# First-layer modulation weights in two transfers, a new order of VectorE's first groups, and moved output biases on GpSimd

## The chip, the cores and the metric

The kernel runs on the 8 cores of one Trainium2 chip. Cores 0 to 3 work on the first batch entry, cores 4 to 7 on the second. Each core computes the whole first layer for its batch entry (2048 tokens) and its own quarter of the tokens in the second layer. The time is that of the slowest core, in microseconds on the device, as the median of several executions. The five engines of a core are TensorE (PE), VectorE (DVE), ScalarE (ACT), GpSimd (POOL) and SyncE (SP), which here only issues transfers. Each engine runs its own list of instructions in order and waits on semaphores for the others.

## The reference, cut to what matters

Two layers of a network with adaptive normalisation, x of 2 x 2048 x 128 in f32:

```
mod = silu(c) @ wmod           -> sa, ca, ga, sb, cb, gb, each 128 wide
h   = layernorm(x) * (1 + ca) + sa
x   = x + ga * attention_block(h)      # layer 0: norm, causal linear attention, output + o_b, norm, gelu FFN
h   = layernorm(x) * (1 + cb) + sb
x   = x + gb * mixture_of_experts(h)
```

The gates ga and gb are pushed away from zero (absolute value at least 0.25, sign kept). The attention block adds its input h to its output before its own second norm; that input is held in `H1` and the output bias `o_b` is added to it. The second layer has the same frame with another attention and another mixture of experts.

## The kernel before, in words

The 2048 tokens lie in 16 tiles of 128, in 4 groups of 4 tiles. Every engine's list of calls is written out by hand, group by group. The change touches only the first 50 us.

**SyncE** issues, in this order: `c`, the whole of `wmod0` (128 x 768), group 0 of x, the packed weights `first` (projection weights, biases), groups 1 to 3 of x, `second`, the expert weights `w1` in four parts, and then, once both modulation products are done (`s_modp` at 2), `wmod1`. `s_wm` counts the landing of `c` and `wmod0`.

**TensorE** waits for `s_wm` at 32 and for the row of silu(c) that VectorE spreads (`CROW`), then makes the six modulation rows in two products, 512 columns into bank 2 and 256 into bank 6. Each f32 product counts as two instructions in the trace. Then come the product of value and output weights (L1459, L1460), and per group the turning of the normalised tiles, projection, key turning, scores, key-value products (L1524), attention, and from 49 us on the widening (L1569) and narrowing (L1580) of the feed-forward part.

**ScalarE** copies the modulation rows out of the banks (`modulation`, L698 to L706), takes `VO` and `VOB`, and normalises a group for the second norm (L689) when GpSimd has made its scale and shift.

**VectorE** per group: `first` takes the statistics of x (L951, L960) and the variance (L965). `centred` computes (x - mean) * (1 + ca) (L986) and needs the scale row from ScalarE. `shifted` multiplies with the reciprocal root and adds sa (L995), then takes the statistics of the result for the second norm, called a2. The order of calls before was first 0, centred 0, first 1, shifted 0, centred 1, first 2, shifted 1, centred 2, shifted 2, then valued 0, features 0 (L1016), first 3, columns (L1004 and L1006, three modulation columns and one product of 128x1), key-value states 0 (L1033, L1036), masked scores 0, centred 3 and so on. `attended` (from L1049) needs the output bias of its group.

**GpSimd** makes every reciprocal root, as a power of -0.5 on 128x4 elements (L578); for a2 the negative mean times the root follows (L586). Its names for the first norm of the block's input and the one behind it are a1 and a2; b and c are the later ones. In the same queue stand the gates (L592 to L599), `output_bias` (`H1` += o_b, 128x512, L606) and `joined` (`H1` * ga, then X += it, L613 and L616). An instruction that waits holds everything behind it in this queue.

Of the kernel before, what the change touches and what calls it, by code (L numbers as in the profile page):

```python
# [21 lines left out]
P = 128  # L22
# [120 lines left out]
def build(nc, d, out):  # L143
    with ExitStack() as ctx:
# [21 lines left out]
        CROW = sb("CROW", [P, 2, P])  # L166
# [354 lines left out]
        def _(sp):  # L521
            sp.dma_start(CT[:, :], d["c"]).then_inc(s_wm, 16)
            sp.dma_start(WMOD[:, :], d["wmod0"]).then_inc(s_wm, 16)
            for g in range(GROUPS):
                src = d["x"][GW * g:GW * (g + 1), :].rearrange("(t p) d -> p t d", p=P)
                sp.dma_start(X[:, gs(g), :], src).then_inc(s_xg[g], 16)
                if g == 0:
                    sp.dma_start(FIRST[:, :], d["first"]).then_inc(s_w, 16)
            sp.dma_start(SECOND[:, :], d["second"]).then_inc(s_second, 16)
            for q in range(4):  # L530
                e = slice(q * E0 // 4, (q + 1) * E0 // 4)
                sp.dma_start(W1[:, e, :], d["w1"][:, e, :]).then_inc(s_w1, 16)
            sp.wait_ge(s_modp, 2)
            sp.dma_start(WMOD[:, :], d["wmod1"]).then_inc(s_wmod1, 16)
# [29 lines left out]
        def _(pool):  # L564
# [36 lines left out]
            def output_bias(g):  # L601

                pool.wait_ge(LNS["a2"]["z"], ln_count("a2", g))
                if g == 0:
                    pool.wait_ge(s_w, 16)
                pool.tensor_tensor(H1[:, gs(g), :], H1[:, gs(g), :], across(OB[:, :]), ALU.add).then_inc(s_h1o, 1)  # L606
# [10 lines left out]

            rsqrt("a1", 0)
            rsqrt("a1", 1)
            rsqrt("a2", 0, True)  # L620
            rsqrt("a1", 2)
            rsqrt("a2", 1, True)
            gates(MOD, 0)
            rsqrt("a2", 2, True)
            output_bias(0)
            output_bias(1)
            rsqrt("a1", 3)
            rsqrt("a2", 3, True)
            rsqrt("b", 0)
            joined(0)  # L630
            output_bias(2)
            rsqrt("b", 1)
# [49 lines left out]
        def _(act):  # L682
# [10 lines left out]
            def modulation(MOD, layer):  # L693

                row = lambda part: BANK[((2, 6), (6, 7))[layer][part // 4]][:, P * (part % 4):P * (part % 4 + 1)]
                size = SIGNS[layer][:, 2:4, :]
                act.wait_ge(s_modp, 2 * layer + 1)
                act.activation(MOD[:, SA, :], row(SA), ACT.Copy)  # L698
                act.activation(MOD[:, CA, :], row(CA), ACT.Identity, bias=1.0).then_inc(s_mod, 1)
                act.activation(MOD[:, GA, :], row(GA), ACT.Copy)  # L700
                act.activation(MOD[:, SB, :], row(SB), ACT.Copy)
                act.activation(size[:, 0, :], row(GA), ACT.Abs)
                act.wait_ge(s_modp, 2 * layer + 2)
                act.activation(MOD[:, CB, :], row(CB), ACT.Identity, bias=1.0)
                act.activation(MOD[:, GB, :], row(GB), ACT.Copy)
                act.activation(size[:, 1, :], row(GB), ACT.Abs).then_inc(s_gates, 1)  # L706
# [220 lines left out]
        def _(dve):  # L927
# [146 lines left out]
            first(0)  # L1074
            centred(0)
            first(1)
            shifted(0)
            centred(1)
            first(2)
            shifted(1)  # L1080
            centred(2)
# [365 lines left out]
        def _(pe):  # L1447
            pe.wait_ge(s_const, 3)
            pe.wait_ge(s_wm, 32)
            pe.wait_ge(s_crow, 2)  # L1450
# [4 lines left out]

            modulate(0, (BANK[2], BANK[6]))
            pe.wait_ge(s_w, 16)
# [197 lines left out]
            expert_input(2)  # L1655
            pe.wait_ge(s_wmod1, 16)
            pe.wait_ge(s_x2, GROUPS)
# [333 lines left out]
```

## Time and profile before

| | |
|---|---|
| Median of 3 executions | 303.45 us (302.97 to 304.84) |
| The profiled execution's own time | 304.68 us |
| Span of its slowest core (core 5) | 303.0 us; all cores 299.4 to 303.0 |
| TensorE products busy | 241.4 us, 80% of the span |
| VectorE busy | 204.4 us, 67% |
| ScalarE busy | 154.1 us, 51% |
| GpSimd busy | 90.3 us, 30% |
| Chain that ended last | TensorE 41%, VectorE 32%, ScalarE 10%, DMA 5%, GpSimd 4% |

The span runs from a core's first to its last instruction; the execution's own time is a little longer. A busy share is an average over stages with different limits: in the first 40 us VectorE is busy nearly throughout while TensorE waits for it, and from 49 to 88 us it is the reverse. The chain follows back from the last instruction to whatever released each step.

### The profile page before, as it was taken

The page shows a single profiled execution, that of the slowest core. Times are in us where ns is not written, and L with a number is a line of the kernel's source. Part 1 is how long each engine was busy: PE and PEld are TensorE (multiplying, and loading weights), DVE is VectorE, ACT ScalarE, POOL GpSimd, SP SyncE. Part 2 cuts the span into 40 slices and gives each one's busy share as a digit, 9 for nine tenths or more (in the row PEclk, how much of TensorE's full clock was granted, in tenths as well). Part 3 has the DMA queues.
Part 4 walks back from the last instruction along what each step waited for, and adds up shares of the span by engine and source line. Part 5 has one row for each costly group of instructions (what it writes and reads, how often), then busy time and mean ns, then how long its engine had stood idle before and what let it go on. Part 6 is the DMA issues. An engine that isn't in the chain of part 4 may idle for free.

```text
span 302.9 us, 5007 instructions; the slowest of 8 cores (299.4 to 303.0 us)
## 1 busy us (share of the span) xinstructions
PE 241.4 (80%) x1740; PEld 158.9 (52%) x1740; DVE 204.4 (67%) x638; ACT 154.1 (51%) x286; POOL 90.3 (30%) x105
## 2 busy tenths in 40 slices
PE   0339989999995889807687698687799999999983
PEld 0117645654441448705586523232467888677761
DVE  1799987497464430498765768789448777877773
ACT  3337357335544412025758688888335546555550
POOL 6249143643411420032210045586520000500000
PEclk9955999999998999855555759999968999999996
DMA  6999920007039920170000004744300650000001
GB/s 143 255 329 342 325 84 2 2 0 277 1 105 340 316 76 4 58 167 3 0 0 1 2 0 106 183 126 115 101 2 2 138 138 4 0 0 0 0 2 35
DMA packets 9288, 28.67 MB, mean 95 GB/s; under 512 B 1128, under 2 KB 3624, under 8 KB 8240
## 3 DMA queue, kind: packets, MB, share of 16 engines
q1 hardware_dynamic: 9264, 28.36, 31.5%
q8 instruction: 14, 0.23, 0.3%
q14 instruction: 10, 0.08, 0.1%
HBM read 28.08 MB, written 0.28 MB: 94 GB/s over the span
## 4 chain that ended last, share of the span: by engine, by line
PE 41%; DVE 32%; ACT 10%; issue 5%; DMA 5%; POOL 4%; SPq 1%; DVEq 0%; ACTq 0%; POOLq 0%
PE pair L1895 6%; PE pair L1569 5%; DVE STATS L951 5%; PE pair L1580 5%; PE pair L1906 4%; DVE PROB L1399 4%; DMA X<-in_x 3%; ACT HPART L911 3%; PE pair L1826 3%; DVE PROB L1296 3%; DVE HPART L1393 2%; PE pair L1724 2%; PE pair L1708 2%; DVE MV L960 2%; POOL RSTD L578 2%
## 5 line engine op out<-in xcount | busy, mean ns | idle before, releaser
L666 POOL TENSOR_TENSOR WPART<-WG,WPART 128x512 fp32r<-128x512 f32 x24 | 31.1, 1322 | 69.2 <-ACT WPART L922 36.5
L1895 PE MATMUL pair<-FTPART,WPART 128*128 128x512 f32 x192 | 50.9, 404 | 0.4 <-DVE RL L1350 0.4
L578 POOL TENSOR_TENSOR RSTD<-VAR,HALF 128x4 f32<-128x4 f32 x25 | 26.4, 1057 | 68.2 <-DVE VAR L965 68.2
L1895 PEld LDWEIGHTS pair<-FTPART,WPART 128*128 128x128 f32 x192 | 37.6, 196 | 8.7 <-issue 0.4
L911 ACT ACTIVATE HPART<-PROB 128x512 fp32r<-128x512 f32 x32 | 20.3, 634 | 32.8 <-DVE PROB L1399 32.8
L886 ACT ACTIVATE PROB<-pair 128x1024 f32<-128x1024 f32 x34 | 32.4, 1029 | 6.1 <-PE pair L1826 4.4
L1393 DVE TENSOR_TENSOR HPART<-PROB,HPART 128x512 fp32r<-128x512 f32 x32 | 23.3, 728 | 16.2 <-ACT HPART L911 15.4
L1906 PE MATMUL pair<-HPART,WPART 128*128 128x512 f32 x96 | 28.7, 408 | 3.6 <-DVE HPART L1393 3.3
L1296 DVE TENSOR_TENSOR PROB<-PROB,MASK 128x128 f32<-128x128 f32 (+1 forms) x34 | 22.2, 675 | 6.2 <-ACT PROB L886 6.1
L1826 PE MATMUL pair<-PROB,VQ 128*32 128x512 f32 (+15 forms) x256 | 19.7, 421 | 6.9 <-DVE PROB L1296 6.8
L1399 DVE TENSOR_TENSOR PROB<-pair,PROB 128x512 f32<-128x512 f32 x32 | 21.9, 683 | 2.6 <-PE pair L1895 2.6
L1906 PEld LDWEIGHTS pair<-HPART,WPART 128*128 128x128 f32 x96 | 17.7, 192 | 9.8 <-DVE HPART L1393 6.6
L916 ACT ACTIVATE PROB<-pair 128x512 f32<-128x512 f32 x32 | 18.7, 583 | 1.1 <-PE pair L1895 1.1
L1761 PE MATMUL pair<-WQKV,FT 128*128 128x128 f32 x32 | 12.1, 480 | 5.3 <-ACT FT L833 3.3
L1826 PEld LDWEIGHTS pair<-PROB,VQ 128*32 128x32 f32 x256 | 6.6, 111 | 17.4 <-DVE PROB L1296 11.3
L1569 PE MATMUL pair<-LATE,SECOND 128*128 128x512 f32 x32 | 15.4, 612 | 0.0
L689 ACT ACTIVATE ZA<-H,SHIFT,RSTD 128x128 f32<-128x128 f32 x16 | 6.6, 480 | 17.1 <-POOL SHIFT L586 17.1
L1580 PE MATMUL pair<-LATE,SECOND 128*128 128x512 f32 x32 | 14.4, 592 | 0.0
L746 ACT ACTIVATE LATE<-pair,FIRST 128x512 f32<-128x512 f32 x16 | 11.0, 687 | 5.9 <-PE pair L1569 5.7
L1811 PE MATMUL pair<-SCRATCH,KPAIR 64*128 64x512 bf16 (+15 forms) x128 | 12.9, 310 | 0.9 <-ACT PROB L886 0.9
L1469 PE MATMUL pair<-IDENT,Z 128*128 128x128 f32 x32 | 5.9, 317 | 8.6 <-ACT Z L689 7.5
L951 DVE BATCH_NORM_STATS2 STATS<-X 128x6 f32<-128x128 f32 x48 | 10.4, 280 | 2.5 <-DMA X<-in_x 1.7
(248 smaller groups left out, 454.0 us busy)
## 6 DMA issues: line engine op xcount, KB each, us to landing
W<-in_w SPq DMA_DIRECT2D x4, 2048.0 KB, 25.3
LATE<-in_w SPq DMA_DIRECT2D x4, 2048.0 KB, 10.4
WG<-in_wg SPq DMA_DIRECT2D x8, 256.0 KB, 3.1
WG<-in_wu SPq DMA_DIRECT2D x8, 256.0 KB, 3.8
WG<-in_wd SPq DMA_DIRECT2D x8, 256.0 KB, 5.3
VQ<-shares SPq DMA_DIRECT2D x8, 256.0 KB, 3.9
X<-in_x SPq DMA_DIRECT2D x4, 256.0 KB, 9.5
WMOD<-in_wmod SPq DMA_DIRECT2D x2, 384.0 KB, 18.1
```

The source lines that it names most:

```text
L578: rstd = pool.tensor_tensor(RSTD[:, g, :], VAR[:, g, :], HALF[:, :], ALU.pow)
L666: i = pool.tensor_tensor(WPART[1][:, m % RING, k, :], WG[:, m % 2, k, :], WPART[0][:, m % RING, k, :], ALU.subtract)
L886: act.activation(PROB[:, u % 4], PAIRS[u % 3][:, :, :], ACT.Exp, scale=SIM_SCALE).then_inc(s_p, 1)
L911: act.activation(HPART[0][:, k % HALVED, :], HS[:, k % HIDDEN, :], ACT.Copy).then_inc(s_hhi, 1)
L1296: dve.tensor_tensor(first, first, mask, ALU.mult).then_inc(s_pm, 1)
L1393: dve.tensor_tensor(HPART[1][:, k % HALVED, :], HS[:, k % HIDDEN, :], HPART[0][:, k % HALVED, :], ALU.subtract).then_inc(s_hlo, 1)
L1399: dve.tensor_tensor(HS[:, n % HIDDEN, :], up_bank(n), SILU[:, n % 2, :], ALU.mult).then_inc(s_hs, 1)
L1569: pe.matmul(BANK[2 + c % 2], F1W[:, P * c:P * (c + 1)], XNT[:, GW * g:GW * (g + 1)], start=True, stop=True).then_inc(s_f1, 1)
L1580: i = pe.matmul(ffn_bank(g), F2W[:, c, :], GH[:, g % 2, c, :], start=(c == 0), stop=(c == FC - 1))
L1826: i = pe.matmul(BANK[6 + q][32 * h:32 * (h + 1), GW - w:GW], VQ[:, kt, QH * q + h, :], PROB[:, u % 4, bank, at:at + w], start=(kt == 0), s ...
L1895: i = pe.matmul(bank, WPART[w][:, m % RING, k, P * c:P * (c + 1)], FTPART[f][:, :], start=(step == 0), stop=(step == 2))
L1906: i = pe.matmul(out_bank(m), WPART[w][:, m % RING, 2, P * c:P * (c + 1)], HPART[f][:, n % HALVED, :], start=(c + step == 0), stop=(c == FC ...
```

## The change

The first layer's weights come in two transfers: columns 0 to 255 (parts sa and ca) ahead of group 0 of x, the other 512 columns behind it. TensorE makes the six rows in three products of 256 columns into banks 2, 3 and 6, the last two behind the second transfer, and ScalarE waits three times instead of twice. `s_wmod1` now counts that transfer too, so the second layer's wait for it goes from 16 to 32, and SyncE waits for three products before it issues `wmod1`.

VectorE's calls become first, centred, shifted for each of groups 0, 1 and 2 in turn. On GpSimd the roots follow that order, `output_bias(0)` goes behind the root of group 3's a1 and waits for the first key-value state (`s_kvs` at 1), and `output_bias(1)` goes behind `joined(0)`.

```diff
--- before.py
+++ after.py
@@ -520,17 +520,18 @@
         @block.sync
         def _(sp):
             sp.dma_start(CT[:, :], d["c"]).then_inc(s_wm, 16)
-            sp.dma_start(WMOD[:, :], d["wmod0"]).then_inc(s_wm, 16)
+            sp.dma_start(WMOD[:, 0:2 * P], d["wmod0"][:, 0:2 * P]).then_inc(s_wm, 16)
             for g in range(GROUPS):
                 src = d["x"][GW * g:GW * (g + 1), :].rearrange("(t p) d -> p t d", p=P)
                 sp.dma_start(X[:, gs(g), :], src).then_inc(s_xg[g], 16)
                 if g == 0:
+                    sp.dma_start(WMOD[:, 2 * P:], d["wmod0"][:, 2 * P:]).then_inc(s_wmod1, 16)
                     sp.dma_start(FIRST[:, :], d["first"]).then_inc(s_w, 16)
             sp.dma_start(SECOND[:, :], d["second"]).then_inc(s_second, 16)
             for q in range(4):
                 e = slice(q * E0 // 4, (q + 1) * E0 // 4)
                 sp.dma_start(W1[:, e, :], d["w1"][:, e, :]).then_inc(s_w1, 16)
-            sp.wait_ge(s_modp, 2)
+            sp.wait_ge(s_modp, 3)
             sp.dma_start(WMOD[:, :], d["wmod1"]).then_inc(s_wmod1, 16)
 
 
@@ -616,18 +617,19 @@
                 pool.tensor_tensor(X[:, gs(g), :], X[:, gs(g), :], H1[:, gs(g), :], ALU.add).then_inc(s_xj, 1)
 
             rsqrt("a1", 0)
+            rsqrt("a2", 0, True)
             rsqrt("a1", 1)
-            rsqrt("a2", 0, True)
+            rsqrt("a2", 1, True)
             rsqrt("a1", 2)
-            rsqrt("a2", 1, True)
             gates(MOD, 0)
             rsqrt("a2", 2, True)
+            rsqrt("a1", 3)
+            pool.wait_ge(s_kvs, 1)
             output_bias(0)
-            output_bias(1)
-            rsqrt("a1", 3)
             rsqrt("a2", 3, True)
             rsqrt("b", 0)
             joined(0)
+            output_bias(1)
             output_bias(2)
             rsqrt("b", 1)
             joined(1)
@@ -692,15 +694,17 @@
 
             def modulation(MOD, layer):
 
-                row = lambda part: BANK[((2, 6), (6, 7))[layer][part // 4]][:, P * (part % 4):P * (part % 4 + 1)]
+                row = lambda part: (BANK[(2, 3, 6)[part // 2]][:, P * (part % 2):P * (part % 2 + 1)] if layer == 0 else
+                                    BANK[(6, 7)[part // 4]][:, P * (part % 4):P * (part % 4 + 1)])
                 size = SIGNS[layer][:, 2:4, :]
-                act.wait_ge(s_modp, 2 * layer + 1)
+                act.wait_ge(s_modp, (1, 4)[layer])
                 act.activation(MOD[:, SA, :], row(SA), ACT.Copy)
                 act.activation(MOD[:, CA, :], row(CA), ACT.Identity, bias=1.0).then_inc(s_mod, 1)
+                act.wait_ge(s_modp, (2, 4)[layer])
                 act.activation(MOD[:, GA, :], row(GA), ACT.Copy)
                 act.activation(MOD[:, SB, :], row(SB), ACT.Copy)
                 act.activation(size[:, 0, :], row(GA), ACT.Abs)
-                act.wait_ge(s_modp, 2 * layer + 2)
+                act.wait_ge(s_modp, (3, 5)[layer])
                 act.activation(MOD[:, CB, :], row(CB), ACT.Identity, bias=1.0)
                 act.activation(MOD[:, GB, :], row(GB), ACT.Copy)
                 act.activation(size[:, 1, :], row(GB), ACT.Abs).then_inc(s_gates, 1)
@@ -1073,11 +1077,11 @@
 
             first(0)
             centred(0)
+            shifted(0)
             first(1)
-            shifted(0)
             centred(1)
+            shifted(1)
             first(2)
-            shifted(1)
             centred(2)
             shifted(2)
             dve.wait_ge(s_voc, 1)
@@ -1446,14 +1450,18 @@
         @block.tensor
         def _(pe):
             pe.wait_ge(s_const, 3)
-            pe.wait_ge(s_wm, 32)
             pe.wait_ge(s_crow, 2)
 
             def modulate(layer, banks):
                 pe.matmul(banks[0], CROW[:, layer, :], WMOD[:, 0:GW], start=True, stop=True).then_inc(s_modp, 1)
                 pe.matmul(banks[1][:, 0:2 * P], CROW[:, layer, :], WMOD[:, GW:6 * P], start=True, stop=True).then_inc(s_modp, 1)
 
-            modulate(0, (BANK[2], BANK[6]))
+            for n, bank in enumerate((BANK[2], BANK[3], BANK[6])):
+                if n == 0:
+                    pe.wait_ge(s_wm, 32)
+                else:
+                    pe.wait_ge(s_wmod1, 16)
+                pe.matmul(bank[:, 0:2 * P], CROW[:, 0, :], WMOD[:, 2 * P * n:2 * P * (n + 1)], start=True, stop=True).then_inc(s_modp, 1)
             pe.wait_ge(s_w, 16)
             pe.wait_ge(s_silu, 2)
             pe.matmul(BANK[7][:, 0:P], VW[:, :], OW[:, :], start=True, stop=True)
@@ -1653,7 +1661,7 @@
             expert_input(1)
             turn_back(3)
             expert_input(2)
-            pe.wait_ge(s_wmod1, 16)
+            pe.wait_ge(s_wmod1, 32)
             pe.wait_ge(s_x2, GROUPS)
             modulate(1, (BANK[6], BANK[7]))
             expert_input(3)
```

## Rows read from the trace of the kernel before

**Rows 1.** Spans of the cores: us, mean granted TensorE clock.

```profile
core 5: 303.0 us, clock 0.878
```

**Rows 2.** Chain of waits, core 5, first 75 us: start us, us, what.

```profile
27.87 1.19 DVE VAR L965
...
29.16 1.13 DVE F2BG L1006
...
49.17 3.82 PE pair L1569 x8
```

**Rows 3.** Busy time by stretch, core 5: engines, granted clock, DMA share, GB/s.

```profile
4.00:5.00 1.00, 0.00 (x0) 0.00 (x0) 0.00 (x0) 0.00 (x0) 1.00 (x1) 1.00 0.44 126
...
6.00:7.00 1.00, 0.00 (x0) 0.00 (x0) 0.08 (x1) 0.30 (x2) 0.00 (x0) 1.00 1.04 350
```

**Rows 4.** Timeline, core 5, start: start us, us, engine, line, operation, idle before.

```profile
7.36 2.05 PE L1453 MATMUL pair<-WMOD,CROW 128*128 128x512 f32 x2 [7.36 <-DVE CROW L931]
8.00 0.87 DVE L951 BATCH_NORM_STATS2 STATS<-X 128x6 f32<-128x128 f32 x4 [0.52 <-DMA X<-in_x]
...
9.20 1.06 PE L1454 MATMUL pair<-WMOD,CROW 128*128 128x256 f32 x2
...
9.39 0.17 DVE L965 TENSOR_SCALAR VAR<-MV 128x4 f32<-128x4 f32 x1
...
9.99 1.14 DVE L986 SCALAR_TENSOR_TENSOR LATE<-X,MV,MOD 128x128 f32<-128x128 f32 x4 [0.43 <-ACT MOD L699]
...
11.05 0.86 DVE L951 BATCH_NORM_STATS2 STATS<-X 128x6 f32<-128x128 f32 x4
...
12.51 1.14 DVE L995 SCALAR_TENSOR_TENSOR LATE<-LATE,RSTD,MOD 128x128 f32<-128x128 f32 x4
12.68 1.05 POOL L578 TENSOR_TENSOR RSTD<-VAR,HALF 128x4 f32<-128x4 f32 x1 [2.00 <-DVE VAR L965]
```

**Rows 5.** Timeline, core 5, 21 to 50 us.

```profile
25.30 0.72 POOL L599 TENSOR_TENSOR MOD<-LATE 128x256 f32<-128x256 f32 x1
25.38 1.19 DVE L1016 SCALAR_TENSOR_TENSOR LATE<-LATE 128x512 f32<-128x512 f32 x1
...
27.64 0.66 PE L1524 MATMUL pair<-VX,KTOK 128*64 128x129 f32 x8
27.76 2.52 POOL L606 TENSOR_TENSOR LATE<-LATE,FIRST 128x512 f32<-128x512 f32 x2
...
30.21 0.28 DVE L1033 COPY LATE<-pair 64x129 f32<-64x129 f32 x1
...
32.17 1.13 DVE L986 SCALAR_TENSOR_TENSOR LATE<-X,MV,MOD 128x128 f32<-128x128 f32 x4
...
33.82 0.68 DVE L1016 SCALAR_TENSOR_TENSOR LATE<-LATE 128x512 f32<-128x512 f32 x1
...
46.47 1.27 POOL L606 TENSOR_TENSOR LATE<-LATE,FIRST 128x512 f32<-128x512 f32 x1
...
49.22 0.16 DVE L1049 TENSOR_SCALAR DEN<-pair 128x4 f32<-128x4 f32 x1
```

**Rows 6.** Timeline, core 5, 50 to 105 us: a last norm of the first layer.

```profile
85.92 0.17 DVE L965 TENSOR_SCALAR VAR<-MV 128x4 f32<-128x4 f32 x1
...
87.22 1.11 DVE L970 TENSOR_SCALAR VX<-X,MV,RSTD 128x128 f32<-128x128 f32 x4 [1.12 <-POOL RSTD L578]
```

**Rows 7.** Timeline, core 6, first 31 us.

```profile
9.85 1.14 DVE L986 SCALAR_TENSOR_TENSOR LATE<-X,MV,MOD 128x128 f32<-128x128 f32 x4
...
25.77 1.19 DVE L1016 SCALAR_TENSOR_TENSOR LATE<-LATE 128x512 f32<-128x512 f32 x1
...
28.89 1.13 PE L1524 MATMUL pair<-VX,KTOK 128*64 128x129 f32 x8
```

**Rows 8.** Busy time by stretch, core 6.

```profile
25.00:30.00 5.00, 4.39 (x28) 3.39 (x28) 4.83 (x15) 3.55 (x9) 4.71 (x6) 0.50 1.00 334
```

**Rows 9.** Timeline, core 7, 30 to 52 us.

```profile
50.46 1.99 PE L1569 MATMUL pair<-LATE,SECOND 128*128 128x512 f32 x4
```

## The prediction

> **What bounds the kernel now.** I began with the spans [rows 1]: the profiled execution took 304.68 us, its slowest core spans 303.0, and what lies around the span is 1.7. The median of the runs is 303.45, 1.2 below that execution. The edits take away or add fixed pieces of the first 50 us, so I carry their sum in microseconds over to the median.
>
> The chain of waits [rows 2] says which engine holds the end. From the first statistics until TensorE widens group 0 at 49.17 the chain is mostly VectorE, and after that mostly TensorE. Two VectorE steps on it are absurdly long: a variance of 128x4 elements takes 1.19 us and a product of 128x1 elements 1.13. The same variance elsewhere takes 0.17 [rows 6]. The reader is to see in the timeline [rows 5] what lies beside them: GpSimd adds two output biases back to back from 27.76 to 30.28, 1.26 each. VectorE gets each short step only as a bias ends. Of the program's order, everything behind 50 us waits for the kernel's own work and for no transfer begun at the start, so a gain that reaches 49.17 should reach the end. That is the assumption on which the size rests.
>
> **The change, part by part.** The sum is for VectorE's path into the widening.
>
> *A. First tokens.* The modulation weights are 384 KB ahead of group 0's tokens; afterwards 128 KB are. The statistics start at 8.00 [rows 4], behind the landing of the tokens. At the rate of the stretch from 6 to 7 us, 350 GB/s, 256 KB are 0.75 us; at that from 4 to 5 us, 126 GB/s, 2.1 [rows 3]. The packets start slowly whatever they hold, so nothing may be gained either. The queue is at its full rate when the tokens move: I take -0.75 (0 to -2.1). The second transfer costs SyncE one more issue and pushes the later tokens by that alone; group 1's are now wanted some 2 us later than at 11.05. The second layer's weights still go out behind W1, the first layer's last product being over before.
>
> *B. Modulation ready.* In front of the first centring VectorE idles 0.43 for the scale that ScalarE copies; on core 6 its row shows no idle time [rows 4, 7]. TensorE's first product pair takes 2.05 us for 512 columns and would take 1.06 for 256 [rows 4], and its weights land sooner by about A. The scale is then ready well ahead. It gives 0.43 on core 5 and nothing on core 6; between the two I take -0.3. The other two products and the later modulation rows on ScalarE slip to about 11.5 us, and the value-output product with them to about 12.5; ScalarE's next work is the normalising of group 0, beyond 14.
>
> *C. Shift directly behind centring.* Now the reciprocal root stands between. From the start of a variance to the VectorE step that needs the root it takes 1.30 us (85.92 to 87.22) [rows 6]; the centring fills 1.06 of it (9.99 to 11.05) [rows 4], and a tenth goes to the handover in front. What is left, 0.14, is a wait in groups 0 and 1; the shift also waits for its own centring to finish, some 0.1 more, and group 2 had this order already: +0.4 in all (0.2 to 0.6). GpSimd's queue fits: a root starts 0.25 behind its variance and takes 1.0, the small product behind it 0.3, so about 1.6 from the second norm's variance; the next first-norm variance comes 1.5 behind (9.39 less 8.00 and a handover), and its own root 0.25 after that. Group 0's normalised rows come some 2.5 us sooner to ScalarE and TensorE, but VectorE is what they waited on.
>
> *D. Gates.* Their last product (0.72, from 25.30) holds the features of group 0 (1.19 against 0.68 for group 1) [rows 5]. The gates now follow one root instead of a root and a shift and end a little sooner against VectorE: -0.2 (0 to -0.5).
>
> *E. The two biases leave.* The variance of group 3 loses 1.19 - 0.17 = 1.02, the 128x1 product 1.13 - 0.17 = 0.96: -2.0 (0 to -2.0). What is late next: VectorE would reach the first state copy about 1.9 behind the end of the features, and TensorE's key-value products end 28.30 - 26.57 = 1.73 behind it [rows 5]. The cover is 0.2 us, no more.
>
> *F. Bias 0 behind the first state copy.* It is released at 30.5 in the old times, but the root of group 3's first norm is still running, so it starts about 0.7 behind the copy's start and takes 1.26. VectorE reads PSUM until the centring of group 3, 1.96 behind the same start (30.21 to 32.17) [rows 5]. A hair is left over: +0.1 (0 to +1.3). The roots of group 3's second norm and of attention output 0, which stand behind the new wait in GpSimd's queue, want results that VectorE makes only after that centring, and the bias itself is first read there; none of them notices.
>
> *G. Bias 1 behind the joining of group 0.* It takes bias 2's place (46.47 to 47.74) and bias 2 runs to 49.0. VectorE works from PSUM until its denominators at 49.22 [rows 5], which read PSUM too: 0, and up to +1.3 if that cover slips.
>
> Sum: -0.75 - 0.3 + 0.4 - 0.2 - 2.0 + 0.1 = -2.75, so 303.45 - 2.75 = **300.7 us**.
>
> On the contention the trace bears a rule out only in part. GpSimd's product of 128x4, the root, runs 12.68 to 13.73 beside a shift of four VectorE steps with two SBUF inputs, and these take 1.14, exactly as the four of the centring [rows 4]. The Trainium skill (GPSIMD Engine Reference, Key points) says that the two engines share SBUF interfaces, with contention where VectorE runs a two-port mode or reads two SBUF inputs. By the page every root beside a centring should cost as the biases do; by the row it costs nothing, and the sum goes by the row.
>
> **The rivals.**
>
> *1. TensorE's clock takes part back.* TensorE starts group 0 some 2 us sooner, but the gates and features it needs next come only 1 us sooner: a hole opens in front of them. The granted clock of core 6 stood at 0.50 (1.2 GHz) through 25 to 30 us [rows 8], and there the key-value products end 30.02 - 26.96 = 3.06 behind the features [rows 7], 1.33 more than on core 5. Before, the bias stalls hid that; in the new kernel it delays the state copy by about 1.1. For it: one of eight cores is enough, for the slowest counts. Against it: cores with an early start of TensorE need not see it. Time: 300.7 + 1.1 = 301.8.
>
> *2. The transfers give nothing.* The start is latency: A is 0 and B, whose weights land no sooner, half: -1.85, 301.6. For it: 44 to 126 GB/s in the first stretches.
>
> *3. Bias 0 meets the centring.* If the copy is early and the root late, F costs the full length 1.26 instead of 0.1: 300.7 + 1.2 = 301.9.
>
> *4. Roots beside centrings contend.* Then each of the three roots now beside a centring holds VectorE for about 1.0, as a bias does in E: 300.7 + 3.0 = 303.7. The shift beside a root [rows 4] speaks plainly against it. This is the case in which the rule of the Trainium skill's GPSIMD Engine Reference would hold for roots too.
>
> *5. Slower: a low clock between 32 and 49 us.* On core 7 the widening starts at 50.46 [rows 9] although its VectorE work was ahead of core 5's; a drop there costs at least 1.3 us. It decides if the new idle times of TensorE put a low stretch three times as costly, 4 us, under the projections of groups 1 to 3 on one core: 300.7 + 4 = 304.7. Below 2.75 it only eats the gain.
>
> *6. More from the start.* If the token landing gains by the slow rate, 2.1 instead of 0.75, and the gates' stall goes fully: 299.1.
>
> **How the numbers follow.** The forecast case has 0.46, rivals 1 to 6 have 0.18, 0.10, 0.08, 0.03, 0.07 and 0.08. The forecast case alone spans 300.0 to 301.4. The range takes in rivals 1, 2 and 3 with their own spread, and part of 6: 299.4 to 302.6. A measurement of this kernel tells about 1% from no change, 3.0 us here, so the line is 300.4. About half of the forecast case lies below it, nearly all of 6, and a little of 1 to 3: faster 0.35. Rival 5 is slower: 0.07 with what I have not thought of. The rest, 0.58, is within 1%.
>
> **What would show it.** A: the first statistics start near 7.25. B: no wait for the modulation in front of the first centring. C: VectorE waits 0.1 to 0.2 for a root before the shifts of groups 0 and 1. D: the features of group 0 take about 0.9. E: the variance of group 3 and the 128x1 product take 0.2 each, and the state copy starts near 27.5. F: the bias ends about when the centring of group 3 starts. G: nothing beside bias 2 is long. The widening of group 0 starts near 46.4. The prediction is wrong if the state copy waits for TensorE, if a first-norm root waits in GpSimd's queue, or if the widening is 2.7 us sooner and the end is not.

## The result, and the profile after

The changed kernel takes 302.16 us (median of 9 executions, 301.6 to 302.94). In some executions, of any kernel, the cores of one die run some per cent longer at a lower granted clock; every time from here on is the median of the executions without that. For the kernel before that is 303.93 over eight, the three behind its 303.45 among them. The ratio of the two is 0.994 (95% interval 0.992 to 0.997), some 1.8 us. The forecast was 300.7 with a range of 299.4 to 302.6 and 0.58 on "within 1%". The time lies in the range and the difference within 1%, but not at the forecast: it is where rival 1 stood (301.8). The gain of 1.8 us is two thirds of the 2.75 forecast, and half a microsecond of the distance to 300.7 lies in the kernel before itself, 303.93 here against the 303.45 that the sum started from. The profiled execution took 301.64 us.

Every line number of `before` is some higher in `after`: statistics L951 are L955, variance L965 is L969, centring L986 is L990, shift L995 is L999, the 128x1 product L1006 is L1010, features L1016 are L1020, state copy L1033 is L1037, denominators L1049 are L1053, key-value products L1524 are L1532, widening L1569 is L1577, root L578 is L579, last gates product L599 is L600, output bias L606 is L607.

Spans, after (core 0 is the slowest; core 5 is read on because [rows 4] and [rows 5] are its rows):

```profile
core: us from the first to the last instruction, mean granted TensorE clock
core 0: 299.9 us, clock 0.881
...
core 5: 296.6 us, clock 0.915
```

The timeline of core 5, first 20 us (start us, us, engine, line, operation, idle time before and its releaser), beside [rows 4]:

```profile
5.67 1.19 PE L1464 MATMUL pair<-WMOD,CROW 128*128 128x256 f32 x2 [5.67 <-DVE CROW L935]
...
6.97 0.87 DVE L955 BATCH_NORM_STATS2 STATS<-X 128x6 f32<-128x128 f32 x4 [1.15 <-DMA X<-in_x]
...
8.44 1.14 DVE L990 SCALAR_TENSOR_TENSOR LATE<-X,MV,MOD 128x128 f32<-128x128 f32 x4
8.62 1.06 POOL L579 TENSOR_TENSOR RSTD<-VAR,HALF 128x4 f32<-128x4 f32 x1 [3.20 <-DVE VAR L969]
...
9.78 1.14 DVE L999 SCALAR_TENSOR_TENSOR LATE<-LATE,RSTD,MOD 128x128 f32<-128x128 f32 x4 [0.20 <-POOL RSTD L579]
...
15.35 1.14 DVE L999 SCALAR_TENSOR_TENSOR LATE<-LATE,RSTD,MOD 128x128 f32<-128x128 f32 x4 [0.18 <-POOL RSTD L579]
```

The tokens land a microsecond sooner than in [rows 4] and the centring no longer waits for the modulation. The shifts now wait 0.18 to 0.20 for their root. The root at 8.62 runs wholly beside the centring at 8.44, which takes 1.14 as ever.

The same core from 22 us on, beside [rows 5]:

```profile
24.36 0.90 DVE L1020 SCALAR_TENSOR_TENSOR LATE<-LATE 128x512 f32<-128x512 f32 x1
...
24.77 0.90 PE L1472 MATMUL pair<-IDENT,MOD 128*128 128x128 f32 x3 [2.67 <-POOL MOD L600]
...
26.03 1.23 PE L1544 MATMUL pair<-LATE 64*128 64x128 f32 x8
...
26.56 0.17 DVE L969 TENSOR_SCALAR VAR<-MV 128x4 f32<-128x4 f32 x1
...
26.83 0.19 DVE L1010 TENSOR_TENSOR F2BG<-FIRST,MODC 128x1 f32<-128x1 f32 x1
...
27.18 1.05 PE L1532 MATMUL pair<-VX,KTOK 128*64 128x129 f32 x8
...
28.29 0.28 DVE L1037 COPY LATE<-pair 64x129 f32<-64x129 f32 x1 [1.27 <-PE pair L1532]
...
28.65 1.28 POOL L607 TENSOR_TENSOR LATE<-LATE,FIRST 128x512 f32<-128x512 f32 x1 [0.83 <-DVE LATE L1037]
```

The two short VectorE steps fell from 1.19 and 1.13 to 0.17 and 0.19, but VectorE then stands 1.27 us before the state copy, which waits for TensorE. TensorE had been idle 2.67 us before the modulation columns (L1472), and its key-value products take 1.05 where [rows 5] have 0.66. The chain of waits of core 5 (start us, us, what), which in [rows 2] held the two VectorE steps, holds TensorE's products in their place:

```profile
24.77 0.90 PE pair L1472 x3
...
26.10 1.16 PE pair L1544 x8
27.25 1.01 PE pair L1532 x8
28.29 0.30 DVE LATE L1037
...
47.27 3.82 PE pair L1577 x8
```

Busy time by stretch of core 5 (the columns of [rows 3]; in front of the DMA share stands the granted clock):

```profile
22.00:24.00 2.00, 0.10 (x1) 0.00 (x0) 1.76 (x12) 1.50 (x4) 1.70 (x3) 1.00 0.99 336
24.00:26.00 2.00, 1.23 (x5) 0.88 (x5) 2.00 (x6) 0.00 (x0) 2.00 (x2) 0.65 0.98 344
26.00:28.00 2.00, 2.00 (x17) 1.75 (x18) 0.85 (x8) 1.79 (x5) 1.36 (x3) 0.50 0.94 328
```

TensorE has next to no work from 22 to 24 us. In the next stretch the granted clock falls to 0.50, its 1.2 GHz level (0.65 on the mean of 24 to 26), and it stays there to 28. All eight cores of the changed kernel show such a stretch somewhere between 23.7 and 30.8 us. What it costs differs: on cores 0, 1, 3, 5 and 7 the state copy waits 1.14 to 1.34 us for TensorE, on cores 2, 4 and 6, where the clock falls later, 0.23 to 0.32.

The mean over the eight cores is steadier than one core. Start times in us, and what lies between them (single profiled executions; the start of the first statistics alone wanders by some 0.3 from one execution of a kernel to the next):

| | first stats | stats to first centring | centring to features | features to state copy | copy to denominators | denominators to widening | widening |
|---|---|---|---|---|---|---|---|
| before | 7.88 | 1.78 | 15.46 | 4.83 | 6.98 | 12.20 | 49.13 |
| after | 6.80 | 1.47 | 15.93 | 3.54 | 7.20 | 11.92 | 46.86 |
| difference | -1.08 | -0.31 | +0.47 | -1.29 | +0.22 | -0.28 | -2.27 |

The -0.28 in front of the widening comes from the clock. On cores 0, 2 and 7 of the kernel before the granted clock is 0.50 for some microseconds between 32 and 39 us, and there this part takes 12.16 to 13.72 us instead of 11.91 to 11.93 on the other five. In the changed kernel no core has a low clock from 31 to 49 us, and all eight take 11.91 to 11.93.

The gain at the widening is not given back later. The twelve runs below bear that out: on each chip the mean of the eight spans, over all executions, falls below that of the kernel before by what the widening gains on its trace, to within 0.4 us (0.7 in e12).

### The profile page after: what moved, and what is told of

Read it like the earlier page. It is cut to its first block, busy times and chain, and to the rows that moved or that the text cites. A ratio compares the mean times of both kernels' runs of the same rounds, so it can differ in the third digit from the quotient of the medians.

```text
span 299.9 us, 5012 instructions; the slowest of 8 cores (295.9 to 299.9 us)
## 1 busy us (share of the span) xinstructions
PE 240.9 (80%) x1742; PEld 158.7 (53%) x1742; DVE 202.3 (67%) x638; ACT 153.8 (51%) x286; POOL 90.2 (30%) x105
## 4 chain that ended last, share of the span: by engine, by line
PE 42%; DVE 30%; ACT 11%; POOL 6%; issue 5%; DMA 3%; SPq 1%; DVEq 0%; ACTq 0%; POOLq 0%
PE pair L1903 6%; PE pair L1577 5%; PE pair L1588 5%; DVE STATS L955 4%; PE pair L1914 4%; DVE PROB L1403 4%; DVE PROB L1300 3%; POOL RSTD L579 3%; ACT HPART L915 3%; ACT PROB L890 3%; DVE HPART L1397 3%; PE pair L1732 2%; PE pair L1716 2%; DVE MV L964 2%; DMA WG<-in_wd 2%
## 5 line engine op out<-in xcount | busy, mean ns | idle before, releaser
L1903 PE MATMUL pair<-FTPART,WPART 128*128 128x512 f32 x192 | 50.2, 400 | 0.4 <-DVE RL L1354 0.4
L579 POOL TENSOR_TENSOR RSTD<-VAR,HALF 128x4 f32<-128x4 f32 x25 | 26.4, 1055 | 64.8 <-DVE VAR L969 64.5
L1914 PE MATMUL pair<-HPART,WPART 128*128 128x512 f32 x96 | 27.9, 399 | 3.7 <-DVE HPART L1397 3.6
L1300 DVE TENSOR_TENSOR PROB<-PROB,MASK 128x128 f32<-128x128 f32 (+1 forms) x34 | 21.5, 657 | 6.7 <-ACT PROB L890 6.4
L1577 PE MATMUL pair<-LATE,SECOND 128*128 128x512 f32 x32 | 15.4, 612 | 0.0
L1755 PE MATMUL pair<-IDENT,ZA 128*128 128x128 f32 x16 | 4.4, 429 | 10.2 <-ACT ZA L691 10.2
L832 ACT ACTIVATE KQS<-NKQ 128x768 bf16<-128x768 f32 (+1 forms) x16 | 8.7, 592 | 6.2 <-DVE NKQ L1234 5.1
```

Of the source, the lines that this page charges most:

```text
L579: rstd = pool.tensor_tensor(RSTD[:, g, :], VAR[:, g, :], HALF[:, :], ALU.pow)
L1300: dve.tensor_tensor(first, first, mask, ALU.mult).then_inc(s_pm, 1)
L1577: pe.matmul(BANK[2 + c % 2], F1W[:, P * c:P * (c + 1)], XNT[:, GW * g:GW * (g + 1)], start=True, stop=True).then_inc(s_f1, 1)
L1903: i = pe.matmul(bank, WPART[w][:, m % RING, k, P * c:P * (c + 1)], FTPART[f][:, :], start=(step == 0), stop=(step == 2))
L1914: i = pe.matmul(out_bank(m), WPART[w][:, m % RING, 2, P * c:P * (c + 1)], HPART[f][:, n % HALVED, :], start=(c + step == 0), stop=(c == FC ...
```

## The experiments

The theory after the result: the two bias stalls are gone, but behind them stands TensorE at half its clock, since nothing feeds it before the modulation columns. The rivals: the transfer, not the biases, brought the gain; the new order of VectorE lost it; the new wait of GpSimd holds something. "Mean" is always over the eight cores; the ratio is to the kernel before on the same chip.

### The biases alone, and the transfer alone

**e1_bias_only**, from the kernel before:

```diff
             rsqrt("a2", 2, True)
-            output_bias(0)
-            output_bias(1)
             rsqrt("a1", 3)
+            pool.wait_ge(s_kvs, 1)
+            output_bias(0)
             rsqrt("a2", 3, True)
             rsqrt("b", 0)
             joined(0)
+            output_bias(1)
             output_bias(2)
```

> The kernel before with one edit: GpSimd's output biases 0 and 1 move as in the change; transfers, modulation and VectorE's order stay. Means over the eight cores, before: first statistics 7.9 us, features of group 0 at 25.1, first state copy at 29.95, widening of group 0 at 49.1. Theory 1 (two stalls of VectorE behind the biases, 2.0 us, and TensorE close behind): features stay at 25.1, the variance of group 3 and the 128x1 product take 0.2 each, state copy near 28.0, widening near 47.2, time 1.9 us less (ratio 0.994). Rival (the stalls hid a wait for TensorE that the old order keeps too): state copy at 28.9 or later, time at most 1.0 less. Rival 2 (the moved biases stall something else): widening within 0.5 of before.

Measured: 303.22 us against 305.3, ratio 0.992 (0.989 to 0.995); mean widening 47.11, 2.02 sooner than before. In time the biases alone give about all that the whole change gives. In the trace their own part is smaller: from the features to the copy it is 3.63 instead of 4.83, 1.20 sooner, where the theory's figures had 2.9 and the rival's 3.8. Another 0.47 of the 2.02 is in the start, which the edit doesn't touch, and 0.29 is the part in front of the widening, 11.92 on all cores. Two cores of this one execution show why it is 3.63. Core 1:

```profile
23.89 0.60 PE L1470 MATMUL pair<-IDENT,Z 128*128 128x128 f32 x4
...
25.63 0.55 PE L1465 MATMUL pair<-IDENT,MOD 128*128 128x128 f32 x3 [1.14 <-POOL MOD L599]
...
26.55 0.72 PE L1537 MATMUL pair<-LATE 64*128 64x128 f32 x8
...
27.19 0.66 PE L1525 MATMUL pair<-VX,KTOK 128*64 128x129 f32 x8
...
27.90 0.28 DVE L1034 COPY LATE<-pair 64x129 f32<-64x129 f32 x1
```

Core 3:

```profile
24.00 1.06 PE L1470 MATMUL pair<-IDENT,Z 128*128 128x128 f32 x4
...
25.68 0.90 PE L1465 MATMUL pair<-IDENT,MOD 128*128 128x128 f32 x3 [0.61 <-POOL MOD L599]
...
26.94 1.23 PE L1537 MATMUL pair<-LATE 64*128 64x128 f32 x8
...
28.10 1.13 PE L1525 MATMUL pair<-VX,KTOK 128*64 128x129 f32 x8
...
29.27 0.28 DVE L1034 COPY LATE<-pair 64x129 f32<-64x129 f32 x1 [1.34 <-PE pair L1525]
```

The features start 0.05 us apart on them (24.94 and 24.99), the state copies 1.37: products at half speed, and the copy waits for them. Four cores (0, 2, 3 and 6) are like core 3, four like core 1. Here no long wait of TensorE is the reason: the slow core has the shorter one, 0.61 against 1.14, and its turning of group 1's tiles in front of it already takes 1.06 where core 1 has 0.60. It has not come to full speed yet. So the stall behind the biases can hide two cases: a TensorE that falls back in a wait, as above, and one that is not up yet.

**e2_split_only**, the kernel before with the two transfers, three products and ScalarE's three waits; VectorE's and GpSimd's order as before.

> The kernel before with the first layer's weights in two transfers and three products; VectorE's order, GpSimd's queue as before. Theory 1 (the start is worth what the profile showed, the order nothing): first statistics near 6.8, features near 23.8, state copy near 28.6, widening near 47.8, time 1.3 less (ratio 0.996). Rival (the landing alone moves, VectorE then waits for group 1's tokens or the modulation): features above 24.4, time less than 0.7 lower.

Measured: 305.25 us, ratio 1.000 (0.997 to 1.003). The first statistics start at 6.93 on the mean and the centring 1.47 behind, both as in the changed kernel, yet the widening is only 0.34 sooner. Core 5 shows who is late next:

```profile
7.53 1.14 DVE L989 SCALAR_TENSOR_TENSOR LATE<-X,MV,MOD 128x128 f32<-128x128 f32 x4
...
9.18 0.88 DVE L954 BATCH_NORM_STATS2 STATS<-X 128x6 f32<-128x128 f32 x4 [0.51 <-DMA X<-in_x]
```

In the old order VectorE takes the statistics of group 1 next, and its tokens, which stand behind 256 KB of weights, have not landed. From the centring to the features it takes 16.38 instead of 15.46 us.

### Transfer and biases in the old order, and TensorE kept busy

**e3_split_bias**, the changed kernel with the order of VectorE and the roots put back:

```diff
             rsqrt("a1", 0)
-            rsqrt("a2", 0, True)
             rsqrt("a1", 1)
-            rsqrt("a2", 1, True)
+            rsqrt("a2", 0, True)
             rsqrt("a1", 2)
+            rsqrt("a2", 1, True)
...
             centred(0)
-            shifted(0)
             first(1)
+            shifted(0)
             centred(1)
-            shifted(1)
             first(2)
+            shifted(1)
```

> The changed kernel with VectorE's old order (a first norm's statistics between centring and shift) and GpSimd's roots in the old order; transfers and biases as changed. Theory 1 (the new order costs a wait for a root per group and opens the hole in TensorE's work, in which its clock falls): features near 23.8 instead of 24.2, TensorE at full clock from 24 to 30 us, state copy near 26.8 instead of 27.7, widening near 46.0 instead of 46.9, time 0.8 to 1.0 below the changed kernel. Rival (the clock falls there whatever the order): state copy within 0.4 of 27.7 and the time as the changed kernel's. Rival 2 (the order pays by giving TensorE group 0 early): slower than the changed kernel by 0.5 or more.

Measured: 303.48 us, ratio 0.994 (0.991 to 0.997), mean widening 46.82: no better than e1 in time, and not the 0.8 to 1.0 below the changed kernel that its theory wanted. Centring to features is 16.36 again. The new order takes 15.93, so it pays for its own waits and saves the one for the tokens. TensorE's wait is short here (0.61 to 1.28), and still the products take 1.23 and 1.13 on two cores (2 and 4); features to copy is 3.30 on the mean. So the old order doesn't end the low speed: it is on four cores in e1 and on two here.

**e4_fill2**, the changed kernel with two products into a bank that nobody reads, between the second group's input and the wait for the modulation columns:

```diff
             attention_input(1)
+            for _ in range(2):
+                pe.matmul(BANK[4], IDENT[:, :], XNT[:, 0:GW], start=True, stop=True)
             pe.wait_ge(s_mod, 2)
```

> The changed kernel with two products of 128x512 that nothing reads, on TensorE between turning group 1's tiles and the modulation columns, where it idles 2.7 us. Theory 1 (the state copy waits because TensorE's clock is at 1.2 GHz from 24 to 30 us after that idle time): no low clock between 22 and 31 us, key-value products end 1.75 behind the features instead of 2.9, state copy near 26.9 instead of 27.7, widening near 46.0, time 0.8 less than the changed kernel. Rival (TensorE's own chain, not its clock, is late): the state copy stays at 27.7 or comes later by what the two products take, and the time does not fall.

Measured: 301.87 us, ratio 0.989 (0.984 to 0.994), mean widening 45.63. Timeline of core 5:

```profile
22.15 1.88 PE L1622 MATMUL pair<-LATE,IDENT 128*128 128x512 f32 x4
...
24.98 0.55 PE L1472 MATMUL pair<-IDENT,MOD 128*128 128x128 f32 x3 [0.95 <-POOL MOD L600]
...
25.90 0.71 PE L1544 MATMUL pair<-LATE 64*128 64x128 f32 x8
...
26.54 0.66 PE L1532 MATMUL pair<-VX,KTOK 128*64 128x129 f32 x8
...
27.25 0.28 DVE L1037 COPY LATE<-pair 64x129 f32<-64x129 f32 x1
...
28.00 1.28 POOL L607 TENSOR_TENSOR LATE<-LATE,FIRST 128x512 f32<-128x512 f32 x1
```

Busy time by stretch of the same core:

```profile
26.00:28.00 2.00, 2.00 (x24) 1.35 (x24) 1.74 (x12) 1.57 (x5) 1.55 (x3) 1.00 1.04 336
```

Four instructions of useless work from 22.15 to 24.03 keep the clock at 1.00 on this core. On core 1 they find TensorE still at half speed (turning of group 1 1.06) and bring it up: they take 2.19, and the modulation columns behind them 0.56. On core 5 the products that count fall from 0.90, 1.23 and 1.05 to 0.55, 0.71 and 0.66, and the copy waits for nobody, on any core. It starts 2.68 behind the start of the features on the mean, where the changed kernel has 3.54 and the kernel before 4.83. That waits of TensorE can make it start slow again each time is also what the Trainium skill says (TensorE: Matmul & The Clock Gate, "HAM oscillation"); the idle time of 2.67 us with 0.50 behind it and the 0.95 with 1.00 behind it agree. The slow cores of e1, with 0.61 in front, are the other case.

### The parts that were left, on a second chip

**e5_changed_again** is the changed kernel.

> The changed kernel once more, unaltered, beside the next three on one chip. Theory 1: widening of group 0 near 46.9 (mean over cores), TensorE's clock low for some microseconds between 23 and 31 us on most cores, 2 us below the kernel before (ratio 0.992 to 0.995). Rival (the difference to the run with two extra products was the chip's): level with e8.

**e6_order_bias** is the changed kernel with one transfer and two products for the modulation, as before.

> The changed kernel without the split: the whole of the first layer's weights in one transfer and two products as before; new order of VectorE and GpSimd, biases moved. Theory 1 (split and order work only together: the split brings group 0 forward by 1.1 and spares the wait for the modulation, 1.4 in all at the first centring): first centring near 9.6, features near 25.5, state copy near 29.0, widening near 48.2, time 0.8 to 1.3 above the changed kernel. Rival (the split gives nothing in any order, as in e2): within 0.4 of the changed kernel.

**e7_split_order** is the changed kernel with the biases at their old place:

```diff
             rsqrt("a2", 2, True)
-            rsqrt("a1", 3)
-            pool.wait_ge(s_kvs, 1)
             output_bias(0)
+            output_bias(1)
+            rsqrt("a1", 3)
             rsqrt("a2", 3, True)
             rsqrt("b", 0)
             joined(0)
-            output_bias(1)
             output_bias(2)
```

> The changed kernel with GpSimd's output biases 0 and 1 at their old place. Theory 1 (the stalls behind the biases hide the low clock): features near 24.2, variance of group 3 and the 128x1 product 1.1 to 1.2 each, state copy near 29.0, 4.8 behind the features as before the change, widening near 48.2, time 1 below the kernel before and 1.0 to 1.3 above the changed one. Rival (the low clock adds to the stalls): state copy at 29.8 or later, no better than before.

**e8_fill2_again** is e4 once more.

> The changed kernel with two products of 128x512 that nothing reads in TensorE's idle time before the modulation columns, once more, beside the changed kernel on one chip. Theory 1 (clock): state copy 2.7 behind the features instead of 3.5, widening 1.0 sooner than e5, time 0.7 to 1.3 below e5. Rival: state copy and time as e5's.

Measured, with the kernel before at 305.07 on this chip:

| | us | ratio (95%) | centring to features | features to copy | widening |
|---|---|---|---|---|---|
| e5 changed | 302.88 | 0.994 (0.991 to 0.997) | 15.92 | 3.77 | 47.32 |
| e6 no second transfer | 303.96 | 0.996 (0.993 to 0.998) | 15.77 | 3.66 | 48.14 |
| e7 biases at the old place | 303.41 | 0.992 (0.990 to 0.995) | 15.93 | 4.53 | 48.07 |
| e8 two unread products | 301.88 | 0.991 (0.987 to 0.994) | 15.89 | 2.69 | 45.99 |

In the new order the second transfer brings the widening forward by 0.82 (e6 to e5): 0.73 in the start and 0.39 in front of the centring, of which 0.3 is lost again up to the denominators. The biases, moved back, cost only 0.75 there (e7 to e5), since under the stalls the low clock is hidden: e7's core 5 has the slow key-value products too (1.13), and its copy waits for nothing. In times e5, e6 and e7 can't be told apart by their intervals. In e5, cores 1, 3, 4, 5 and 7 are still at half speed when the wait before the modulation columns begins (turning of group 1 1.06) and have 0.90 for the columns behind it; cores 0, 2 and 6 have the columns at 0.55 and fall back afterwards. In e8, five cores come to the two unread products in the same state (1.06) and have 0.49 to 0.55 for the columns behind them. So the long wait both delays the full speed and undoes it. e8 stands 1.0 us below e5; its interval overlaps e5's, but it comes at 301.9 on both chips, and the copy follows the features 1.08 sooner than in e5, as it did by 0.86 in e4 against the changed kernel's first trace.

### Tokens ahead of weights, and GpSimd's wait

**e9_tokens_first** is e3 with the second part of the weights issued behind group 1's tokens:

```diff
-                if g == 0:
+                if g == 1:
                     sp.dma_start(WMOD[:, 2 * P:], d["wmod0"][:, 2 * P:]).then_inc(s_wmod1, 16)
```

> The kernel of e3 (split, old order, biases moved) with group 1's tokens issued ahead of the second part of the weights. Theory 1 (in the old order the split's gain is lost because group 1's tokens now land behind VectorE): no wait for tokens in front of group 1's statistics, from first centring to features 15.4 us on the mean as before the change, instead of 16.4; features near 23.7, state copy near 27.1, widening near 46.0, time 0.6 to 1.0 below e3. Rival (VectorE waits there for the later modulation rows or ScalarE): still 16 or more.

Measured: 300.25 us (median of 4) against 304.31, ratio 0.988 (0.983 to 0.992). The wait of e2 and e3 is gone. Core 0:

```profile
7.60 1.14 DVE L990 SCALAR_TENSOR_TENSOR LATE<-X,MV,MOD 128x128 f32<-128x128 f32 x4
...
8.65 0.86 DVE L955 BATCH_NORM_STATS2 STATS<-X 128x6 f32<-128x128 f32 x4
```

Centring to features is 15.39, the old order's own length, so the tokens of group 1 were what e2 lost its gain to. The mean widening is at 45.56, 1.3 before that of the changed kernel. Part of that, the first statistics at 6.28 instead of 6.9, no theory here had foreseen.

**e10_tokens_warm** is e9 with three unread products behind the value-output product and the two of e4 before the modulation columns:

```diff
             pe.matmul(BANK[7][:, P:2 * P], VBB[:, :], OW[:, :], start=True, stop=True).then_inc(s_vo, 1)
+            pe.wait_ge(s_xg[0], 16)
+            for _ in range(3):
+                pe.matmul(BANK[4], IDENT[:, :], X[:, 0:GT, :].rearrange("p t d -> p (t d)"), start=True, stop=True)
```

> e9 with three products that nothing reads on TensorE behind the value-output product, and two in front of the modulation columns. Theory 1 (in the old order the state copy waits on the cores whose TensorE is still slow at 25 us, as in e1 and e3): key-value products end under 1.9 behind the features on all cores, state copy at most 2.9 behind their start instead of 3.3 to 3.6, widening near 45.5, time as the changed kernel's with two products or up to 0.5 below it. Rival (products before group 0 don't bring the full clock earlier, or it falls again): as e9, or slower by what they hold up.

Measured: 299.75 us (median of 5), ratio 0.984 (0.981 to 0.988), the lowest median here, 4.6 below the kernel before and 2.4 below the changed one's own median, that on another chip. Core 5:

```profile
25.28 0.66 PE L1535 MATMUL pair<-VX,KTOK 128*64 128x129 f32 x8
...
25.99 0.28 DVE L1037 COPY LATE<-pair 64x129 f32<-64x129 f32 x1
```

Features to copy is 3.00 against e9's 3.46, where three cores (1, 6 and 7) still had slow products, and the widening is 0.36 sooner. In time the two can't be told apart: 299.75 and 300.25, intervals that overlap, and a mean of the eight spans over all these executions of 296.5 and 296.4. So what separates this kernel from the changed one is there in e9 already, and no run shows that the five unread products add to it, or what the early three are worth by themselves.

**e11_fill2_nowait** is e4 without `pool.wait_ge(s_kvs, 1)`.

> The changed kernel with the two extra products, without GpSimd's wait for the first state copy in front of output bias 0. Theory 1 (bias 0 stands behind the root of group 3's first norm anyway, which ends 0.5 us behind the start of the copy): the bias starts within 0.3 of where it started, widening and time as e4 and e8, ratio 0.989 to 0.991. Rival (the wait is what keeps it off VectorE's short steps): the variance or the 128x1 product takes over 0.8, or the centring of group 3 is longer, and the time rises by 0.8 or more.

Measured: 301.50 us, ratio 0.991 (0.988 to 0.995), as e4 and e8. The bias starts at 28.00 on core 0, directly behind its root, as it does with the wait on e4's core 5 (28.00 above). The wait costs nothing once the clock is up, because the root ends later than the copy releases it.

### The same two products in the kernel before

**e12_before_fill2**: e4's edit on the kernel before.

> The kernel before with the same two unread 128x512 products in front of the modulation columns as in the filled versions of the changed kernel. Theory (TensorE's hole costs only where the short VectorE steps no longer hide it): the two output biases still hold the variance and the 128x1 product for 1.19 and 1.13, so the state copy starts 3.6 us behind the features as in the kernel before, the widening moves less than 0.3, and the ratio is 0.997 to 1.003; only on cores whose copy waited for TensorE in the kernel before (core 6, 28.89 for the products at half speed) does a few tenths of a microsecond come back. Rival (the products help by themselves, by raising the clock for more than this stage): the widening is still not earlier, but the whole is 1.2 to 1.5 us shorter as it was in the changed kernel, ratio 0.995 to 0.996.

Measured: 304.05 us against 303.87, ratio 1.001 (0.999 to 1.004); features to copy 4.84, before 4.83. The mean widening comes at 48.48, 0.65 sooner where less than 0.3 was expected; 0.33 of it is in the start and 0.24 in front of the widening, places where the traces of one kernel differ as well, and the time doesn't follow it. Core 5:

```profile
27.02 2.51 POOL L606 TENSOR_TENSOR LATE<-LATE,FIRST 128x512 f32<-128x512 f32 x2
...
27.13 1.19 DVE L965 TENSOR_SCALAR VAR<-MV 128x4 f32<-128x4 f32 x1
...
28.32 0.66 PE L1524 MATMUL pair<-VX,KTOK 128*64 128x129 f32 x8
28.42 1.13 DVE L1006 TENSOR_TENSOR F2BG<-FIRST,MODC 128x1 f32<-128x1 f32 x1
...
29.48 0.28 DVE L1033 COPY LATE<-pair 64x129 f32<-64x129 f32 x1
```

The stalls stand and the products end before them. So the unread products are worth nothing by themselves: they give back what a low clock costs only where TensorE is what the next step waits for.

## Why the prediction was right or wrong, step by step

- **The assumption** that what reaches 49.17 reaches the end held, as said above. The sum fell short before that point.
- **A, tokens sooner by 0.75:** right. The eight kernels with group 1's tokens behind the second transfer start the statistics at 6.65 to 7.25 on the mean, 6.94 over all, the four with one transfer (before, e1, e6, e12) at 7.41 to 7.88, 7.68 over all: 0.74. In the changed kernel's own trace it is 1.08.
- **B, 0.3 less in front of the centring:** right, 0.31.
- **C and D:** together right (+0.2 forecast, +0.18 measured), each by itself a little more than forecast, so that the sum fits is in part luck. C is +0.47: all three groups, not only groups 0 and 1, show a wait of 0.18 to 0.20 for the root (group 2's stands at 20.91 on core 5). D is -0.29, features 0.90 as said. What the steps left out is that the new order also protects the early start: without it A and B are lost to group 1's tokens (e2), which A named only as tokens that are "wanted some 2 us later". As many bytes stand ahead of these tokens as before the change, so they land no sooner, while VectorE comes to them sooner.
- **E, the biases give 2.0:** this step failed, in its cover. Both short steps shrank as forecast (0.17 and 0.19), by 1.96 on core 5. But the sum took VectorE as the one that is late next, with TensorE's products done 1.73 behind the features. That figure rested on core 5's rows at full clock [rows 5]; the 3.06 of core 6 [rows 7] went only into rival 1. What the runs show in its place: TensorE is late next, on all eight cores of the changed kernel, and its products end 1.94 to 3.05 behind the features. From the features' end to the copy the change gave -1.0 on the mean (3.64 to 2.64); with TensorE kept busy (e4) -1.86, nearly the forecast. The term of 2.0 is too large by 1.0. One of the prediction's own signs of being wrong was a state copy that waits for TensorE, and it does.
- **F, +0.1:** the bias itself costs nothing (copy to denominators 6.99 in e4, 6.98 before). The +0.22 in the changed kernel is again the low clock: it stands on the five cores (0, 2, 3, 4 and 6) whose projections of group 1 (L1501) take 1.92 or 1.93, and not on the three with 1.03 to 1.54.
- **G, 0:** right. Biases 1 and 2 run 44.55 to 47.07 on core 5, the denominators come at 47.32, and nothing beside them is long.
- **Rival 1** came true, at its place and near its price: 1.1 forecast for the copy, 0.9 to 1.1 measured between the filled and unfilled kernel, and 302.16 us against its 301.8. What was said against it, that cores on which TensorE starts early need not see it, did not hold: the hole had 0.61 to 1.24 us on the cores before and has 2.06 to 2.67 now, and the low stretch is on all eight, if on three of them almost too late to cost. But the hole is only one of two causes: where the stalls go and the hole stays short (e1), four cores lose 1.3 us all the same, since TensorE isn't up yet.
- **Rivals 2, 3, 5:** out. The transfers give 0.74; the bias ends at 29.93 before the centring at 30.25 even on the slowed copy; and between 32 and 49 us, rival 5's place, the change takes low stretches away instead of adding one.
- **Rival 4** fell as the prediction had it: the root beside the centring leaves 1.14 in three groups. The contention in the key points of the Trainium skill's GPSIMD Engine Reference is borne out where a 128x512 bias stands beside VectorE's 128x1 product of two inputs (1.13, without it 0.19), and not by the 128x4 roots.
- **Rival 6:** the early start gave 1.08 in one trace, not 2.1.

The forecast would have been 301.7 with the mean cost of the low clock in E. The half microsecond that is left to 302.16 is the one by which the kernel before itself stood above its 303.45. The parts that were measured, -0.74, -0.31, +0.18, -1.0, +0.22 and the unforeseen -0.28 in front of the widening, come to -1.93 against 1.8 us in time; that the last two nearly cancel is luck of the sum.

## What to carry to other kernels

Before a stall of one engine is taken away, write down what the next engine would deliver at its half clock, not only at the clock of the rows at hand: the stall may hide slow products, as it did here on core 6 before the change and on six of the eight cores in e7. An order that starts that engine sooner can besides widen the hole that slows it. Where such a hole cannot be closed with real work, a few unread products in it are cheap, but only where someone waits for TensorE; behind another stall they give nothing. And an early transfer pays only up to the next operand in the same queue: look at which tile the consumer asks for second.

## What the runs showed of the hardware

- The granted clock of a stretch can stand at 1.00 while products run at half speed, early in a kernel. Busy time by stretch of e1, core 3, the stretch in which the products above take 1.23 and 1.13:

```profile
26.00:28.00 2.00, 2.00 (x13) 1.50 (x11) 1.76 (x12) 0.88 (x3) 1.54 (x3) 1.00 1.06 336
```

  Core 1 has 0.72 and 0.66 for the same products. In e5 it is so on five cores. The length of a known product is the surer reading.
- GpSimd's hold on VectorE differs with what GpSimd does, in these rows: a 128x512 addition of two operands holds a 128x4 step from 0.17 to 1.19, the 128x256 gates product lengthens the features from 0.68 to 0.90 or 1.19 by how they overlap, a 128x4 root leaves the centring at 1.14.
- Why the first tokens land another 0.6 us sooner when tokens and not weights follow them (e9, e10: 6.28 and 6.36) stays open; both were on one chip.
